# Last chunk of two long cross-attention layers: the first score of the next pair ahead of the first turned bank, and other banks copied by VectorE

**Profile.** The page is one execution under the profiler, slowest core; times in us unless marked ns, Lnnn a source line. Parts: engine busy times, 40 slices in busy tenths (PEclk is TensorE's granted clock), DMA queues, the critical chain, the costliest instruction groups (busy, mean ns, idle before and its releaser), DMA issues.

```text
span 1523.1 us, 34464 instructions
## 1 busy us (share of the span) xinstructions
PE 1445.4 (95%) x14200; PEld 1097.6 (72%) x14200; DVE 972.9 (64%) x1853; ACT 948.9 (62%) x1440; POOL 9.7 (1%) x22
## 2 busy tenths in 40 slices
PE   6899998899999999999998999999999999999889
PEld 5698987667777777777676976677776777777654
DVE  5612394588777777778875137777677776768632
ACT  3211242378787888888882117877778887778711
POOL 0000000000000000000000000000000000000000
PEclk9999999999999999999999999999999999999989
DMA  9586975483434355344404656333434343423346
GB/s 391 226 365 240 343 242 205 187 293 123 160 122 160 122 197 187 135 152 171 146 9 194 251 202 225 125 143 122 146 122 147 122 146 122 146 86 116 150 202 262
DMA packets 59339, 274.44 MB, mean 180 GB/s; under 512 B 6960, under 2 KB 7216, under 8 KB 52400
## 3 DMA queue, kind: packets, MB, share of 16 engines
q1 hardware_dynamic: 59184, 272.24, 48.8%
HBM read 163.03 MB, written 6.42 MB: 111 GB/s over the span
## 4 chain that ended last, share of the span: by engine, by line
PE 79%; DVE 8%; ACT 5%; issue 5%; DMA 2%; SPq 1%; POOL 0%; DVEq 0%; POOLq 0%; ACTq 0%
PE T L958 15%; PE O L981 9%; PE S L733 8%; PE S L944 8%; PE O L958 8%; PE T L916 6%; PE T L929 5%; PE O L916 3%; PE O L1332 3%; PE O L733 2%; ACT sc L1424 2%; PE S L1053 2%; DVE sc L1911 2%; PE O L929 2%; PE O L1124 1%
## 5 line engine op out<-in xcount | busy, mean ns | idle before, releaser
L1911 DVE CUSTOM_DVE_ANT_0 sc<-S,mask_bias,small 128x896 f32<-128x896 f32 x336 | 377.6, 1149 | 35.2 <-PE S L944 35.1
L1424 ACT ACTIVATE sc<-sc,small 128x1792 f32<-128x1792 f32 x168 | 300.1, 1787 | 2.7 <-DVE small L1911 1.0
L1410 ACT ACTIVATE pT<-T 128x512 f32<-128x512 f32 x365 | 212.2, 599 | 84.4 <-PE T L958 84.2
L958 PE MATMUL T<-consts,sc 128*128 128x128 f32 x1558 | 235.1, 281 | 2.6 <-ACT sc L1424 1.6
L981 PEld LDWEIGHTS O<-pT,arena 128*32 128x32 f32 x6272 | 164.8, 110 | 74.8 <-issue 72.3
L958 PEld LDWEIGHTS T<-consts,sc 128*128 128x128 f32 x1558 | 169.8, 141 | 60.1 <-issue 39.1
L981 PE MATMUL O<-pT,arena 128*32 128x128 f32 x6272 | 194.4, 274 | 8.9 <-ACT pT L1410 8.9
L944 PE MATMUL S<-keys,q 64*128 64x512 f32 (+1 forms) x896 | 151.0, 414 | 10.0 <-DVE small L1911 9.7
L1877 DVE COPY pT<-T 128x512 f32<-128x512 f32 x152 | 104.9, 690 | 71.6 <-PE T L958 70.6
L1410 ACT ACTIVATE pT<-O 128x512 f32<-128x512 f32 x195 | 116.7, 598 | 50.0 <-PE O L958 49.9
L916 PE MATMUL T<-ctx_in,packs 128*128 128x448 f32 x316 | 131.7, 541 | 1.1 <-issue 1.1
(11 more groups left out here) (402 smaller groups left out, 1754.4 us busy)
## 6 DMA issues: line engine op xcount, KB each, us to landing
keys<-keys_hl SPq DMA_DIRECT2D x224, 448.0 KB, 4.4
ctx_in<-in_ctx_cols SPq DMA_DIRECT2D x46, 896.0 KB, 5.4
wide<-in_ctx_rows SPq DMA_DIRECT2D x14, 896.0 KB, 4.8
wide<-in_up_L0f SPq DMA_DIRECT2D x8, 1408.0 KB, 8.7
sc<-in_ctx_cols SPq DMA_DIRECT2D x10, 896.0 KB, 6.1
wide<-in_up_L2f SPq DMA_DIRECT2D x8, 1024.0 KB, 7.0
wide<-in_down_L2f SPq DMA_DIRECT2D x8, 1024.0 KB, 5.5
wide<-in_up_L3f SPq DMA_DIRECT2D x4, 2048.0 KB, 8.7
```

The costliest lines, as they stand in the source:

```text
L958: last = nc.tensor.transpose(ring(plan, u)[:, t * P:(t + 1) * P], weights_of(2 * m + i)[:, b * P:(b + 1) * P], ident)
L1410: nc.scalar.activation(pT2[:, g * BANK:(g + 1) * BANK], ring(plan, u), ACT.Copy).then_inc(s["t_act"], 1)
L1424: nc.scalar.activation(weights_of(n), weights_of(n), ACT.Exp, bias=n_best[c % 2][:, h:h + 1], scale=-1.0, accum_out=l_new[c % 2][:, h:h + ...
L1911: V.tensor_tensor_reduce(weights_of(n)[:, i * HC:(i + 1) * HC], S4f[:, n % 2 * 2 * BANK:n % 2 * 2 * BANK + HC], mask_bias[:, i * HC:(i + 1 ...
```

**Old kernel.**

| what | value |
|---|---|
| median of three runs | 1523.8 us (1523.37 to 1524.93) |
| profiled execution | 1524.85 us, span 1523.1 us |
| TensorE busy | 1445.4 us, 95% |
| VectorE busy | 972.9 us, 64% |
| ScalarE busy | 948.9 us, 62% |
| chain that ended last | PE 79%, DVE 8%, ACT 5%, issue 5% |

**Computes.**

```python
q = _split_heads(Q @ Wq.T + bq)
k = _split_heads(K @ Wk.T + bk)
v = _split_heads(V @ Wv.T + bv)
scores = jnp.einsum('bhqd,bhkd->bhqk', q, k) * scale
scores = jnp.where(mask == 0, -jnp.inf, scores)      # L3x: a bias is added instead
attn = jax.nn.softmax(scores, axis=-1)
out = jnp.einsum('bhqk,bhkd->bhqd', attn, v)
```

**Patch.** For the first seven of the last chunk's eight pairs (m from 48 to 54, in both layers), TensorE makes the first half of the next pair's scores ahead of turned bank 0 and not behind it. VectorE runs the two passes of that half first and copies banks 3 and 4, where it copied bank 0, ran the passes, and copied bank 4. ScalarE copies banks 0, 1, 2, 5 and 6, where it copied 1, 2, 3, 5 and 6. The multiply, the second score and the exponentials keep their places.

```diff
+def scores_ahead(m):
+
+    return PAIRS - NP <= m < PAIRS - 1
+
+
+def dve_banks(m):
+
+    return (3, 4) if scores_ahead(m) else (0, 4)
+
+
 def emptied_by(u):
-    return "act" if u[0] == "V" or u[0] == "T" and u[2] not in (0, 4) else "dve"
+    return "act" if u[0] == "V" or u[0] == "T" and u[2] not in dve_banks(u[1]) else "dve"
...
                 for m in range(PAIRS):
+                    if scores_ahead(m):
+                        scores(m + 1, 0)
                     turn(m, 0)
-                    if m + 1 < PAIRS:
+                    if m + 1 < PAIRS and not scores_ahead(m):
                         scores(m + 1, 0)
                     turn(m, 1)
                     turn(m, 2)
...
                 for m in range(PAIRS):
-                    take_turned(m, 1)
-                    take_turned(m, 2)
+                    for g in range(3):
+                        if g not in dve_banks(m):
+                            take_turned(m, g)
...
                     for g in (3, 5, 6):
-                        take_turned(m, g)
+                        if g not in dve_banks(m):
+                            take_turned(m, g)
...
                 for m in range(PAIRS):
                     c, j = divmod(m, NP)
-                    take_turned(m, 0)
+                    if not scores_ahead(m):
+                        take_turned(m, 0)
                     if m + 1 < PAIRS:
                         for n in range(2):
                             take_scores(2 * m + 2 + n, 0)
+                    if scores_ahead(m):
+                        take_turned(m, 3)
                     take_turned(m, 4)
```

**Estimate beforehand.** The prediction took the last chunk's loop of three engines, with the sixth turn behind bank two's copy, as the bound. Seven pairs in two layers at 0.23 us added 3.2 us: 1527.0 us, range 1522.6 to 1529.0.

**Effect.** The kernel needs nearly the same time, 0.23% more.

The kernel with the change takes 1527.56 us (median of 13 runs, 1526.32 to 1528.77), the kernel before, run beside it, 1524.45 us (13 runs, 1521.21 to 1527.20). The ratio is 1.0023, with a 95% interval from 1.0016 to 1.0031: slower by 3.1 us in the medians, by 2.4 to 4.7 us in the interval. The profiled execution of after took 1526.32 us, with a span of 1524.5 us; of two single executions like these a microsecond or two is not to be explained, so the loop is compared inside the chunk.

The account below looks back on a forecast made before the run.

Parts of the forecast that it names:

- three engines wait for one another in a loop: Last chunk: TensorE, VectorE and ScalarE wait for one another pair by pair, none full; one turn takes 7.53 us.
- the sixth turn, released by bank two's copy: Last chunk's pairs: bank five's transposes need the ring bank that ScalarE's copy of bank two frees, 0.65 us after its start.
- bringing the first score forward relieves VectorE: Last chunk's pairs: first score and its two passes come about 0.6 us earlier for VectorE, but that path no longer binds.
- the copy of bank three, given away by ScalarE: Last chunk's pairs: this copy lay beside the binding path, so ScalarE giving it away saves nothing.
- a wait for VectorE: Second score behind the sixth turn: 0.07 us of slack, cutting the 0.26 us delay to 0.19 us in such a pair.
- 0.23 us a pair: Loss taken for each changed pair, between 0.19 us with slack and 0.26 us without; seven pairs in two layers, 3.2 us.
- The term of bank two's copy: ScalarE behind the exponentials: bank two's copy begins at 1408.20 instead of 1407.94, so the sixth turn comes 0.26 us later.
- strongest other way: Something else releases the sixth turn; only 14 x 0.07 = 1.0 us goes, 1522.8 us; chances 0.13 faster, 0.41 within 0.2%.

**Why the prediction was right.**

The change makes the kernel 0.23% slower, 3.1 us (1527.56 us; 1527.0 us was predicted, range 1522.6 to 1529.0), because ScalarE now copies bank zero behind the two exponentials of a pair, ahead of banks one and two. TensorE turns banks through a ring of three, so its later turns wait for these copies, and behind the sixth turn (the transposes of bank five) come the second score, its passes and the next exponential. Every pair of the last chunk got longer by this, 7.66 us instead of 7.47 us on average, the first pair of each chunk aside. With 448 of bank zero's 512 columns left out of the copy the pair took 7.29 us, and the kernel 1519.71 us.

- The prediction said that three engines wait for one another in a loop, and that the sixth turn, released by bank two's copy, sets its length. That ScalarE's copy of bank zero delays the sixth turn is shown: with most of it left out, the copy of bank two, the sixth turn and the pair all came 0.37 to 0.38 us earlier. That it does so through bank two's copy is not shown, and is only one of two ways. The prediction left out the other: the fourth turn itself goes into bank zero's place in the ring. After the change it waits 0.35 us for that copy, and the sixth turn starts straight behind it and its eight transposes, 0.90 us later. With only the first score moved, bank two was copied 0.26 us ahead of the sixth turn, and this distance was 0.90 us all the same. Bank two's copy is done 0.07 us ahead of the sixth turn, so either way alone would put the sixth turn at nearly the same time. A run that makes only bank one's copy shorter would tell them apart; there is none.
- It said that bringing the first score forward relieves VectorE, but that this path no longer binds. The first pass did start 0.7 us earlier, and VectorE's wait for the second half's score stayed as it was (0.24 and 0.25 us). With VectorE's copies of banks three and four cut from 0.69 to 0.23 us the pair stayed at 7.66 us.
- It said that the copy of bank three, given away by ScalarE, saves nothing. In the pair shown ScalarE waits 0.75 us for bank five at that place, where it waited 0.26 us before, so the time of one copy became idle time.
- It put the sixth turn 0.26 us later, 0.07 us of which a wait for VectorE would hide in some pairs, and took 0.23 us a pair, 14 x 0.23 = 3.2 us. Measured: the sixth turn came 0.21 us later (5.18 against 4.97 us behind the exponential), a pair became 2.59 / 14 = 0.185 us longer, and the 14 pairs 2.59 us. The term of bank two's copy was too large by 0.05 us: the prediction spaced ScalarE's copies by 0.50 us, and in a row they follow each other by 0.47 to 0.48 us. The wait of 0.07 us stood in full in only two of the 14 pairs. That 3.2 us comes so near the 3.1 us of the medians is in part luck, since the loop gives 2.59 us and the rest lies outside it.
- Its strongest other way was that something else releases the sixth turn, and that then nothing is lost. TensorE's own row of turns does bring the sixth turn to its place at least as much as bank two's copy does, but that row waits for bank zero's copy too, so there is a loss either way. That the copy of bank zero costs nothing is ruled out by the run with most of it left out.

The Trainium skill, page "ScalarE: Activation LUTs", section "What ACT_TABLE_LOAD costs", gives a ScalarE instruction a fixed part and 0.833 ns for each element. By it, 448 columns less would be an estimated 0.37 us; the pair became 0.37 us shorter, so the trace agrees. The same section has instructions with immediate scale and bias take 186 ns beside the elements and overlap by about 93 ns in a row; that would space copies of 512 columns by an estimated 0.52 us, where the trace has 0.47 to 0.48, and the trace decides.

The two halves of the change don't add up in the loop. With the banks reshared alone a pair took 7.77 us, with the first score moved alone 7.89 to 7.98 us, with both 7.66 us. Each half alone makes VectorE late as well: in the first it copies bank four when the second half's score is ready, in the second it copies bank zero ahead of the first passes. Together they take VectorE off the path, and what is left is ScalarE's row of copies, with bank zero at its head. The times of the whole kernel show only the second difference: 1531.35 us with the score moved alone, but 1526.39 us with the banks reshared alone, which is not told apart from the 1527.56 us of both.

What stays open is the difference between the loop and the whole kernel. For the change the loop gives 2.59 us and the medians 3.1, and the interval, 2.4 to 4.7 us, holds both. With the banks reshared alone the loop gives 4.40 us and the interval is 1.1 to 4.0 us; with the short copy of bank zero the loop gives 2.51 us less than before and the interval 2.9 to 5.9 us less. So stretches outside the changed chunk took part, in code that no run changed. The profiles show the last stage among them, with its clock, as the section on the hardware tells; why it differs between the kernels was not tried.

**What to carry to other kernels.**

In a loop of engines that wait for one another, a copy costs by what waits behind it, and not by the engine's busy share: ScalarE copied five banks for each pair before and after, but with bank zero ahead of the others the pair took 7.66 us, and with most of that copy left out 7.29 us. Before moving an operation off one chain, look at what its new place delays: the instruction that frees the buffer which the next stage is waiting for should come first in its engine's list. Where two waits end within a tenth of a microsecond of each other, as at the sixth turn here, look at both: when one alone is taken away, the other is due at almost the same time. Two moves that each make a loop longer can still be better together than either, so what each is worth is read from the wait that is left.

**What the runs showed of the hardware.**

The last stage, in which nothing was changed, did not take the same time in every profile. From the start of the last exponential of L3x to the end of the span it was 1523.1 - 1435.31 = 87.8 us in the kernel before and 1524.5 - 1435.23 = 89.3 us in the kernel after; with the banks reshared alone it was 85.0 us, with the first score alone 89.2 us, with the short copy of bank zero 86.1 us, with VectorE's copies shortened 89.1 us. The granted clock goes with it: worked out from the granted clock of the four stretches of 10 us from 1445 to 1485 us, TensorE was at 1.2 GHz for an estimated 3.4 us of them in the two kernels with 85.0 and 86.1 us, and for 10 to 14 us in the four others. Busy time by stretches, columns: window, PE, PEld, DVE, ACT and POOL busy (instructions), granted clock of TensorE, DMA share, GB/s. Before:

```profile
1455.00:1465.00 10.00, 7.46 (x35) 6.77 (x35) 6.42 (x30) 0.30 (x2) 0.55 (x1) 0.65 0.35 144
1465.00:1475.00 10.00, 9.15 (x33) 3.64 (x34) 2.19 (x5) 2.90 (x3) 0.00 (x0) 0.83 0.00 0
```

After:

```profile
1455.00:1465.00 10.00, 5.33 (x35) 4.43 (x36) 6.56 (x30) 0.30 (x2) 0.55 (x1) 0.93 0.33 138
1465.00:1475.00 10.00, 9.15 (x22) 2.58 (x22) 1.39 (x2) 1.92 (x3) 0.00 (x0) 0.56 0.00 0
```

In the kernel before the clock was low for part of the first stretch (0.65), where both kernels got the same 35 matmuls done; in the kernel after it was nearly full there (0.93) and fell at its end, so that the next stretch, with the matmuls of the last layer, ran mostly at 1.2 and not at 2.4 GHz (0.56), and got 22 matmuls done in place of 33. So where a fall of the clock lands can move the end by a microsecond or more, as far as these two profiles show, without any of the changed instructions. The times of single runs go the same way: the nine runs of the kernel with the short copy took 1517.4 to 1518.2 us where the mean granted clock was 0.996, and 1520.8 to 1522.0 us where it was 0.991 or 0.992. Differences of that size are better read from the loop itself than from two spans.
